# Two encoder layers and attention in one block, with h laid over x and the next stage's data loaded early

## The diff under test

The three stages share one block, so the barriers between them go. Semaphores carry what they guarded. SBUF tiles are reordered so that a stage's tiles lie over tiles that are already free: h over x, s over the half of h_hi that the last pass no longer reads (with q beside it), and raw attention weights over z.

At the first seam, the first four tiles of W2 are loaded and three are split, and the first two units of z are normalised, before the ninth chunk is evacuated; the stores of the ninth chunk come after the fourth W2 tile's load. TensorE turns the first unit once banks 4 to 7 are copied.

At the second seam, the last pass of the second layer is issued from within attention: four of the twelve weight pieces are loaded at its fifth tile, s of the first batch block at its ninth, and two pieces are split after the tenth. The other pieces are loaded after the last stores of s, and are split between the first projections and their evacuations.

The diff, cut to its core (`before` holds the semaphores and steps that the stage ahead leaves over):

```diff
 # second layer, SyncE
+                if isinstance(a, int) and (e, a) == (0, 0) and k < RING:
+                    sp.wait_ge(before["w_lo_done"], before["tiles"] - RING + k + 1)
...
                     for k in range(KT):
+                        if (e, a, k) == (0, 0, RING):
+                            before["store"]()
                         load_w(e, a, N * e, k)
 # second layer, ScalarE
             for k in range(3):
                 hi(0, 0, k)
+            before["evacuate_hi"]()
             act.wait_ge(consts_loaded, 32)
 # second layer, VectorE
             for k in range(3):
                 lo(k, k)
-            dve.wait_ge(consts_loaded, 32)
+            dve.wait_ge(before["var_ready"], 3)
             normalise(0, 0)
             normalise(0, 1)
+            before["evacuate_lo"]()
+            dve.wait_ge(consts_loaded, 32)
 # second layer, TensorE, turn
+                    else:
+                        if j == 0:
+                            pe.wait_ge(before["ident_step"], 2)
+                        pe.wait_ge(before["y_copied"], before["banks"] + 4 + j + 1)
 # attention, tiles
-        s = [[sb(f"s_{e}{part}", [P, DT, N, BLK], F32R) for part in ("hi", "lo")] for e in "ri"]
+        s_and_q = sb("s_and_q", [P, 8, 2, 512], F32R)
 # attention, SyncE
-                        sp.dma_start(s[e][part][:, :, :, :].rearrange("p d n q -> p (d n q)").bitcast(F32),
-                                     t["sT"][part, e, b].rearrange("p d n q -> p (d n q)"))\
+                        sp.dma_start(s_and_q[:, 4 * e + 2 * part:4 * e + 2 * part + 2, 0, :].bitcast(F32),
+                                     t["sT"][part, e, b].rearrange("p (c d) n q -> p c (d n q)", c=2))\
...
-            split.load(sp, 0)
-            split.load(sp, 1)
-            for slot in range(4):
-                sp.wait_ge(t["s_stored"][slot], 32 * 2 * N)
-            load_s(0)
-            for j in range(2, 12):
+            for k in range(KT):
+                before["load_w"](k)
+                if k == 4:
+                    sp.wait_ge(before["turned"], 64)
+                    for j in range(4):
+                        split.load(sp, j)
+                if k == 8:
+                    sp.wait_ge(before["w_used"], SECOND_LAYER - KT + 1)
+                    sp.dma_start(bqk[:, :, :], t["bqk"]).then_inc(consts_loaded, 16)
+                    for slot in range(4):
+                        sp.wait_ge(t["s_stored"][slot], 32 * 2 * N)
+                    load_s(0)
+            before["store"]()
+            for j in range(4, 12):
                 split.load(sp, j)
 # attention, TensorE, first projections
                     if is_first:
                         pe.wait_ge(split.lo_done, 2 * m + 2)
+                        pe.wait_ge(before["s_lo_done"], NB * (2 * N - 1) + (j + 4) % 8 + 1)
 # attention, ScalarE
-            for j in range(12):
+            for k in range(3, KT):
+                before["hi"](k)
+                if k == 9:
+                    for slot in range(4):
+                        act.wait_ge(t["s_stored"][slot], 32 * 2 * N)
+                    split.hi(act, 0)
+                    split.hi(act, 1)
+            before["evacuate_hi"]()
+            for j in range(2, 6):
                 split.hi(act, j)
             act.wait_ge(consts_loaded, 48)
-            projections_hi(0)
+            for m in range(4):
+                projections_hi(0, (2 * m, 2 * m + 1))
+                if m < 3:
+                    if m == 2:
+                        act.wait_ge(t["s_last_stored"], 32 * DT)
+                    split.hi(act, 6 + 2 * m)
+                    split.hi(act, 7 + 2 * m)
             values_copy(0)
```

More of the change, by code:

```diff
@@ L61, in scratch, with encoder_first_layer @@
         return self.nc.dram_tensor(name, shape, dt, kind="Internal").ap()
-def encoder_first_layer(nc, chip, t):
+def encoder_first_layer(nc, chip, t, block):
     CH = 9
@@ L72, in sb @@
             return mem.enter_context(nc.sbuf_tensor(name, shape, dt))
-        x_raw = sb("x_raw", [P, 2, B])
+        ids = sb("ids_sb", [P, RT, N], I32)
+        sb("a_gap", [P, 96])
         x_hi = sb("x_hi", [P, KT, B], F32R)
@@ L80, in encoder_first_layer @@
         y = sb("y_rows", [P, RT, 512])
+        x_raw = sb("x_raw", [P, 2, B])
         bias = sb("bias1", [P, 512])
         stats = sb("stats", [P, RT, CH - 1, 6])
-        ids = sb("ids_sb", [P, RT, N], I32)
         x_loaded = [chip.sem(f"a_x_loaded{i}") for i in range(2)]
@@ L102, in encoder_first_layer @@
         ident_step = chip.sem("a_ident_step")
-        block = mem.enter_context(nc.Block())
+        last = t["last"] = {"w_lo_done": w_lo_done, "w_used": w_used, "y_copied": y_copied, "var_ready": var_ready, "ident_step": ident_step,
+                            "tiles": KT * CH, "banks": RT * (CH - 1)}
         @block.sync
@@ L129, in _, with store_last @@
             sp.wait_ge(gathered, 16 * RT * N)
-            for r in range(RT):
-                sp.wait_ge(y_biased, RT * (CH - 1) + r + 1)
-                sp.dma_start(t["y"][CH - 1, r], y[:, r, :]).then_inc(t["y_last_stored"], 16)
+            def store_last():
+                for r in range(RT):
+                    sp.wait_ge(y_biased, RT * (CH - 1) + r + 1)
+                    sp.dma_start(t["y"][CH - 1, r], y[:, r, :]).then_inc(t["y_last_stored"], 16)
+            last["store"] = store_last
         @block.gpsimd
@@ L191, in chunk @@
                         hi(c + 1, k)
-                evacuate(c)
+                    evacuate(c)
             chunk(0, True, False)
@@ L199, in _ @@
             chunk(CH - 1, False, True)
+            last["evacuate_hi"] = lambda: evacuate(CH - 1)
         @block.vector
@@ L225, in chunk, with evacuate @@
                         lo(c + 1, k)
+                    evacuate(c, False)
+            def evacuate(c, is_last):
                 dve.wait_ge(bias_loaded, 16 * (c + 1))
@@ L247, in _ @@
             chunk(CH - 1, False, True)
-            dve.wait_ge(var_ready, 3)
+            last["evacuate_lo"] = lambda: evacuate(CH - 1, True)
         @block.tensor
@@ L276, in load_y_unit, with encoder_second_layer @@
                    .rearrange("r p f -> p r f")).then_inc(t["y_loaded"][u % 2], 16)
-def encoder_second_layer(nc, chip, t):
+def encoder_second_layer(nc, chip, t, block):
     RING = 4
@@ L296, in encoder_second_layer @@
         z = t["z"]
-        h_raw = sb("h_raw", [P, 2, 512])
+        ln = sb("ln", [P, 2, 2, KT])
+        b2 = sb("b2", [P, 2 * N * DT])
+        b2_now = sb("b2_now", [P, DT])
+        sb("b_gap", [P, 24])
         h_hi = sb("h_hi", [P, KT, B], F32R)
@@ L304, in encoder_second_layer @@
         s_lo = sb("s_lo", [P, NB, 512], F32R)
-        ln = sb("ln", [P, 2, 2, KT])
-        b2 = sb("b2", [P, 2 * N * DT])
-        b2_now = sb("b2_now", [P, DT])
+        h_raw = sb("h_raw", [P, 2, 512])
         y_loaded = t["y_loaded"]
@@ L342, in encoder_second_layer @@
         FULL = [full_piece(i) for i in range(NB)]
-        block = mem.enter_context(nc.Block())
+        before = t["last"]
+        last = t["last"] = {"turned": turned, "w_used": w_used, "s_lo_done": s_lo_done}
         @block.sync
@@ L363, in _, with store_last @@
                         load_w(e, n + 1, N * e + n, k)
[L364 to L373, removed]
+            for k in range(KT):
+                load_w(1, N, 2 * N - 1, k)
+            def store_last():
+                for i, _, dt, half in last_pieces(1):
+                    for part, src, done in ((0, s_hi, s_hi_done), (1, s_lo, s_lo_done)):
+                        sp.wait_ge(done, NB * (2 * N - 1) + i + 1)
+                        sp.dma_start(
+                            t["sT"][part, 1, half * 8:half * 8 + 8, :, dt, N - 1, :].rearrange("b p q -> p b q"),
+                            src[:, i, :].rearrange("p (b q) -> p b q", q=BLK).bitcast(F32)).then_inc(t["s_last_stored"], 16)
+            last["load_w"] = lambda k: load_w(1, N + 1, 2 * N - 1, k)
+            last["store"] = store_last
         @block.gpsimd
@@ L414, in hi @@
                 act.wait_ge(w_loaded[k % RING], 4 * (tile - k % RING) + 16)
-                if not (isinstance(a, int) and tile < RING):
+                if isinstance(a, int) and tile < RING:
+                    act.wait_ge(before["w_used"], before["tiles"] - RING + k + 1)
+                else:
                     act.wait_ge(w_used, tile - RING + 2)
@@ L457, in _ @@
                     if u == 4:
+                        if e == 0:
+                            act.wait_ge(t["y_last_stored"], 16 * RT)
                         evacuate(e, 0, N * e, half_pieces(0), ACCS * e)
@@ L465, in _ @@
                     token(e, n)
[L466 to L469, removed]
+            for k in range(3, KT + 3):
+                hi(1, N, k)
+            evacuate(1, N, 2 * N - 1, last_pieces(0), ACCS + 7 * (N - 2) + 6)
+            last["hi"] = lambda k: hi(1, N + 1, k)
```

(138 more changed lines are left out.)

1 line of the change is left out of this document (removed).

## The computation

```
h = gelu(layernorm(x @ W1.T + b1) * g1 + be1)      # 2048 wide
s = (h @ W2.T + b2).reshape(1024, 4, 512)          # 4 tokens of 512
```

```
q, k, v = s_r, s_i @ W{q,k,v}_{r,i}.T + b          # six 512x512 weights
mag = sqrt(ar**2 + ai**2 + 1e-8) / 8               # ar, ai: complex scores of q and k
out_r, out_i = softmax(mag) @ v_r, softmax(mag) @ v_i
```

## The kernel as it stood

| | before |
|---|---|
| time, median of 3 runs | 3205.28 us (3204.51 to 3206.98) |
| profiled execution, its own time | 3205.78 us |
| its span | 3204.2 us |
| TensorE (PE) busy | 3033.5 us (95%) |
| VectorE (DVE) busy | 1472.0 us (46%) |
| ScalarE (ACT) busy | 992.8 us (31%) |
| granted TensorE clock, mean | 0.976 of full |

### Its profile

One profiled execution on the slowest core, in us unless ns is written; L12 is line 12 of the kernel. 1 busy time (PEld: TensorE's weight loads), 2 busy tenths in 40 slices (PEclk: granted clock), 3 DMA queues, 4 the chain that ended last, 5 costly groups with the idle time before them and its releaser, 6 DMA issues. The chain is left out here.

```text
span 3204.2 us, 42198 instructions
## 1 busy us (share of the span) xinstructions
PE 3033.5 (95%) x16336; PEld 2544.0 (79%) x16336; DVE 1472.0 (46%) x2392; ACT 992.8 (31%) x1606; POOL 213.5 (7%) x283
## 2 busy tenths in 40 slices
PE   9999999999999999999799999999899999488886
PEld 7888888887788888888699999999788888256556
DVE  3222222221531135113377666676733442788871
ACT  3111111111621136113333333433423231534432
POOL 4000000000101121012000000000000000000000
PEclk9999999999999999999899999999999999799997
DMA  5222222222643345246512222212624331411100
GB/s 175 76 79 79 77 77 79 79 83 78 182 124 100 101 136 159 76 102 164 178 76 92 105 105 105 81 76 105 217 99 150 139 110 67 143 38 53 59 7 7
DMA packets 138973, 323.17 MB, mean 101 GB/s; under 512 B 22784, under 2 KB 55568, under 8 KB 132752
## 3 DMA queue, kind: packets, MB, share of 16 engines
q1 hardware_dynamic: 112880, 231.85, 21.5%
q0 software_dynamic: 26016, 90.28, 9.4%
HBM read 219.31 MB, written 102.76 MB: 101 GB/s over the span
## 5 line engine op out<-in xcount | busy, mean ns | idle before, releaser
L41 PE MATMUL psum<-w_hi,x_hi 128*128 128x512 f32 x1152 | 449.5, 390 | 8.0 <-DVE w_lo L205 8.0
L42 PE MATMUL psum<-w_lo,x_hi 128*128 128x512 f32 x1152 | 449.2, 390 | 0.0
L43 PE MATMUL psum<-w_hi,x_lo 128*128 128x512 f32 x1152 | 449.1, 390 | 0.0
L41 PE MATMUL psum<-h_hi,w_hi 128*128 128x512 f32 x1024 | 399.7, 390 | 3.8 <-DVE s_lo L502 3.2
L43 PE MATMUL psum<-h_hi,w_lo 128*128 128x512 f32 x1024 | 398.5, 389 | 0.0
L42 PE MATMUL psum<-h_lo,w_hi 128*128 128x512 f32 x1024 | 398.4, 389 | 0.0
L205 DVE TENSOR_TENSOR w_lo<-w_raw,w_hi 128x512 fp32r<-128x512 f32 x144 | 99.1, 693 | 559.8 <-ACT w_hi L171 559.6
L475 DVE TENSOR_TENSOR w_lo<-w_raw,w_hi 128x512 fp32r<-128x512 f32 x176 | 121.6, 692 | 440.0 <-ACT w_hi L417 439.2
L171 ACT ACTIVATE w_hi<-w_raw 128x512 fp32r<-128x512 f32 x144 | 90.8, 631 | 603.5 <-PE psum L43 603.4
L41 PEld LDWEIGHTS psum<-w_hi,x_hi 128*128 128x128 f32 x1152 | 216.9, 188 | 53.1 <-DVE x_lo L220 7.9
L417 ACT ACTIVATE w_hi<-w_raw 128x512 fp32r<-128x512 f32 x176 | 110.8, 630 | 464.9 <-PE psum L43 455.9
(11 more groups left out here) (260 smaller groups left out, 6018.6 us busy)
## 6 DMA issues: line engine op xcount, KB each, us to landing
w_raw<-in_w SPq DMA_DIRECT2D x320, 256.0 KB, 2.6
y_scratch<-y_rows POOLq DMA_DIRECT2D x64, 256.0 KB, 2.3
z<-y_scratch POOLq DMA_DIRECT2D x16, 1024.0 KB, 6.5
oT_scratch<-o_hi SPq DMA_DIRECT2D x16, 1024.0 KB, 3.9
oT_scratch<-o_lo SPq DMA_DIRECT2D x16, 1024.0 KB, 5.9
oT_hi<-oT_scratch SPq DMA_DIRECT2D x16, 1024.0 KB, 10.4
oT_lo<-oT_scratch SPq DMA_DIRECT2D x16, 1024.0 KB, 12.1
ri_in<-RI_scratch SPq DMA_DIRECT2D x8, 2048.0 KB, 8.1
```

The source lines that it names most:

```text
L41: pe.matmul(out, a_hi, b_hi, start=start, stop=False)
L42: pe.matmul(out, a_hi, b_lo, start=False, stop=False)
L43: return pe.matmul(out, a_lo, b_hi, start=False, stop=stop)
```

## On the chip

Run time stayed within half a per cent, down by 0.48%.

| | before | after |
|---|---|---|
| time, median | 3205.81 us (6 runs) | 3190.20 us (6 runs, 3188.35 to 3193.69) |
| ratio | | 0.9952, 95% interval 0.9942 to 0.9962 |
| profiled execution's span | 3204.2 us | 3186.8 us |
| TensorE (PE) busy | 3033.5 us | 3033.9 us |

A forecast was written before the change was run, and what follows sets the result against it. TensorE was taken to set the pace in the stretches touched, except for long waits at two seams: 3205 - 10 (first seam) - 15 (second seam) = 3180; predicted 3179 us, range 3172 to 3188.

The forecast's parts named there:

- Early rows: First seam: rows normalised before the chunk is evacuated remove most of TensorE's 11.2 us wait; gain taken as 10 us.
- VectorE's bias additions might hold up the first h_lo: First seam: VectorE now normalises before it adds the bias, which may delay the first h_lo; no separate size given.
- Early s and weights: Second seam: s and four of twelve weight pieces loaded during the last pass, q_r starts at once; gain 15 us, at most 18.
- The forecast new wait at q_i: Second seam: some of the early start becomes a new wait for weights at q_i; no separate size given.
- the last conversion of weights: Second seam: values need all weights; last conversion near 1569, values end near 1582 where they ended near 1597.
- I count nothing for it: Attention loop: bound by TensorE, with s now landing in 2 KB pieces; no gain or loss counted.
- The way to a slower kernel: Attention loop: new layout makes s land late in 15 turns; 2.5 us each costs 38 us, about 3218; slower: 0.03.
- A reading that missed: Stretches the change touches: TensorE idles under 1.2 us at a time, except waits of 11.2 and 17.3 us where blocks ended.

## Afterwards

### Why the prediction was wrong: both seams paid, and the attention loop took a part back

The forecast was 3179 us, 3172 to 3188. The measured outcome, 3190.2 us against 3205.81 us, is made up in the main of three things. The rows normalised early at the end of the first layer are worth 9.0 us (with that order undone alone the kernel took 3199.19 us). The early s and weights at the end of the second layer are worth 13.0 us (with their loading undone alone it took 3203.21 us). The new layout of s in SBUF costs about 6 us in the attention loop (with s back in one contiguous run per partition, and all else kept, it took 3184.2 us, which is inside the forecast's range). Each of these differences is good to some 1 us, since the kernel before took 3204.63 us beside these three kernels and 3205.81 us beside the change; with each time taken against its own kernel before, they are 10.2, 14.2 and 4.8 us. So the parts add up to 16.0 or 19.6 us where 15.6 us were measured. The stages of the two traces agree: 10.7 and 13.5 us won at the two seams, 6.0 us lost in the loop and 3.5 us in the h products.

- **Early rows, 10 us forecast: right.** The way from the last x product to the first h product went from 18.95 to 8.30 us, of which about 1 us was lost again in h matmuls 0.43 us apart in place of 0.23 us. The forecast that VectorE's bias additions might hold up the first h_lo came true too: ScalarE waited 0.66 us for it.
- **Early s and weights, 15 us forecast: right in mechanism, 1.5 us too large.** The way from the last h product to the last copy of v went from 55.85 to 42.35 us. The forecast new wait at q_i is there, 5.31 us, since eight of the twelve weight pieces are issued behind the last stores of s. The forecast let the last conversion of weights set the end. That conversion came where forecast, 29 us after the last h product, but TensorE came to the values only 30 us after it: it had stopped at q_i, and the 18 matmuls after the stop stood 0.21 us apart in place of 0.12 us, at a granted clock of 0.50 from 1550.60 to 1554.60 us.
- **The attention loop, "I count nothing for it": the step that failed.** I had reasoned that the loop is bound by TensorE, and that s would therefore be hidden. The trace of the kernel before shows only 0.5 us of waits for s there, all in the first turn, but the absence of waits says nothing of the margin. TensorE used s 5.71 us after the first of a turn's loads was issued, and the two loads that it needs had landed at 4.84 us in the median turn, at 5.22 us in the worst. The change writes each load of s in two runs per partition, and the two then land at 5.77 us in the median turn and at 6.89 us in the worst. So TensorE starts on s 0.41 us later on average, and a turn grows by as much, from 43.98 to 44.39 us. Over the whole loop that is 6.0 us, of which 4.9 us are on record as TensorE waiting for s.
- **The way to a slower kernel** was that same late s, at 2.5 us a turn. The mechanism came true at 0.41 us a turn, a sixth of it.
- **The h products**, for which nothing was counted, took 731.97 us in place of 728.45 us. About 1 us is the slow start named above. About 1.2 us is lost in the last pass: SyncE's queue stood 7.2 us until the stores of s had landed, before it could load s early, and ScalarE waited 9.19 us for the weight tile queued behind. The rest, some 1.2 us, falls where the second encoder's rows are first turned: the granted clock is 0.88 there from 1170 to 1180 us, and 1.00 in the kernel before at the same work. Why is open.
- **A reading that missed:** the forecast had TensorE idle for less than 1.2 us at a time outside the seams. Two waits of 1.6 us for a low part of s stand inside the second layer, before and after the change alike, so nothing hung on it.

That the pattern of the load is the main cause of the missing gain, 6.0 us of it, is shown from both sides. With one run per partition and everything else of the change kept, the waits for s in the loop fall from 4.9 to 1.0 us, the turn to 44.02 us and the time to 3184.2 us. With the kernel before and only the pattern changed, q far from s and no early start, the turn grows to 44.45 us and the time by 7.7 us, to 3214.01 us. So neither q beside s nor the earlier start is needed for the loss. It is not the number of runs beyond the first either: with four runs of 1 KB per partition the issue stays at 548 ns and the turn is 44.46 us. The issue alone does not explain it. In the median turn the two loads land 0.9 us later than before; two issues, each some 0.2 us longer, are about half of that, and the rest passes between the end of the second issue and its landing. Why the transfer itself takes longer was not tried.

The Trainium skill, in "DMA: Bandwidth & Descriptors", section "Anatomy of one DMA — SWDGE (gpsimd) path", calls descriptor generation small and variable, and says that many descriptors can be emitted before it shows. That section is about transfers issued by GpSimd, and these are issued by SyncE. The runs here agree in that four runs per partition cost no more issue time than two (548 ns), and differ in that two cost 0.2 us more than one (342 ns).

### What to carry to other kernels

An engine that never waits in a loop may still have a transfer that lands just in time: before changing the layout of what a transfer writes, compare its landing with its first use, not with the idle time: here 0.5 to 1 us lay between them. Where a tile is laid over another, keep each load one contiguous run per partition, if need be by changing the layout of the tile underneath: here that is worth about 6 us of a gain of some 21 us. And a load that is moved early passes its cost, and what it has to wait for itself, on to whatever queues behind it, so move all that the next stage waits for, or the next piece becomes the wait.

### What the runs showed of the hardware

- One load of 512 KB from DRAM takes SyncE's queue about 342 ns to issue with one 4 KB run per partition, and 548 ns with two runs of 2 KB or four of 1 KB.
- Of two such loads issued in a row the second landed 4.8 us after the first was issued with one run per partition, 5.8 us with two runs and 6.0 us with four (medians of the loop's turns; 6.1 us with two runs in the kernel before).
- Eight stores of s, 256 KB each in runs of 256 bytes, took SyncE's queue 8.4 us to issue at the second seam (1532.59 to 1540.97); the weight pieces behind them were issued from 1541.01 on.
- After a pause of 5.31 us in the second seam, 18 matmuls of the projections stood 0.21 us apart, then 0.12 us; the granted clock was 0.50 there (the lower of its two levels, 1.2 GHz), then 1.00. After the 8.30 us of the first seam, with transpositions in it, the first h matmuls stood about 0.43 us apart, then 0.23 us; the granted clock was 0.52 from 801.70 to 803.92 us, then 1.00.
